# Key and query rounding, normalisation and gate factors on GpSimd, with the experts four slots apart

## The edit

The second copy of the key and query parts (the rounded one) moves from ScalarE to GpSimd, which makes it from the first, just ahead of its own subtraction. The normalisation after the mean and variance, and the product (tanh + 1) * g of an expert, move from VectorE to GpSimd; the latter becomes two instructions. The gate, up and down steps of the experts get regular slots, four apart from slot 24; a down step and the next expert's gate share a slot. The step count that plans the maxima around them is unchanged.

```diff
-for n, slot in enumerate((27, 28, 30, 32, 33, 34, 35, 36, 38, 40, 41, 42, 43, 45, 47, 48, 49, 50, 51, 53, 55, 56, 57, 58)):
-    BESIDE[0].setdefault(slot, []).append(f"{('gate', 'up', 'down')[n % 3]}{n // 3}")
+EXPERT_AT = {'gate': [24, 28, 32, 36, 40, 44, 48, 52], 'up': [27, 31, 35, 39, 43, 47, 51, 55], 'down': [28, 32, 36, 40, 44, 48, 52, 56]}
+for _name, _slots in EXPERT_AT.items():
+    for _e, _slot in enumerate(_slots):
+        BESIDE[0].setdefault(_slot, []).append(f"{_name}{_e}")
...
 # GpSimd
+            def normalise(t, site):
...
+                for q in range(QT):
+                    s = g.tensor_scalar(xn[:, site % 2, q, :], src[:, q, :], mv[:, site, q, 0:1], rstd[:, site, q:q + 1],
+                                        ALU.subtract, ALU.mult)
+                s.then_inc(xn_ready[site], 1)
...
             def split_keys(t, layer, c):
...
                 hold(act_free, t.act(f"key{layer}.{c}"))
+                if c == 0:
+                    hold(key_out, t.before(1 - layer, layer, COPIES, COPIES, BASE))
+                link(g.tensor_copy(rounded(kpart[0][:, s]), kpart[1][:, s]))
                 g.tensor_tensor(kpart[1][:, s], kpart[1][:, s], kpart[0][:, s], ALU.subtract).then_inc(kparts_ready, 1)
...
             def split_queries(t, which):
...
+                link(g.tensor_copy(rounded(qpart[:, w, 0, :]), qpart[:, w, 1, :]))
                 g.tensor_tensor(qpart[:, w, 1, :], qpart[:, w, 1, :], qpart[:, w, 0, :],
                                 ALU.subtract).then_inc(qparts_ready[which], 1)
...
+            def gate_factor(t, e):
+                hold(tg_ready, t.done(-3, NE, e + 1 + BASE))
+                link(g.tensor_scalar(tg, tg, 1.0, 1.0, ALU.add, ALU.mult))
+                g.tensor_tensor(tg, tg, gb, ALU.mult).then_inc(factor_ready, 1)
...
 # ScalarE
-                    a.copy(kpart[1][:, at:at + n], MS[:, 0:n])
-                    a.copy(rounded(kpart[0][:, at:at + n]), MS[:, 0:n]).then_inc(act_free, 1)
+                    a.copy(kpart[1][:, at:at + n], MS[:, 0:n]).then_inc(act_free, 1)
...
-                a.activation(qpart[:, which % 3, 1, :], MS[:, 0:T], ACT.Identity, bias=v)
-                a.activation(rounded(qpart[:, which % 3, 0, :]), MS[:, 0:T], ACT.Identity, bias=v).then_inc(act_free, 1)
+                a.activation(qpart[:, which % 3, 1, :], MS[:, 0:T], ACT.Identity, bias=v).then_inc(act_free, 1)
...
 # VectorE
-            def normalise(t, site):
...
-                dve.wait_ge(tg_ready, t.done(-3, NE, e + 1 + BASE))
-                link(v.scalar_tensor_tensor(out=tg, in0=tg, scalar=1.0, in1=gb, op0=ALU.add, op1=ALU.mult))
+                dve.wait_ge(factor_ready, t.done(-3, NE, e + 1 + BASE))
```

More of the change, by code:

```diff
@@ L511, in flamingo_gated_blocks @@
         self_scored = sem("self_scored")
-        mean_ready, rstd_ready, xn_ready = ([sem(f"{n}{i}") for i in range(4)] for n in ("mean_ready", "rstd_ready", "xn_ready"))
+        mean_ready, xn_ready = ([sem(f"{n}{i}") for i in range(4)] for n in ("mean_ready", "xn_ready"))
         nm_ready, nparts_ready = sem("nm_ready"), sem("nparts_ready")
@@ L519, in flamingo_gated_blocks @@
         a1_ready, a2_ready, sq_ready, h2_ready = sem("a1_ready"), sem("a2_ready"), sem("sq_ready"), sem("h2_ready")
-        e_ready, wts_ready, tg_ready = sem("e_ready"), sem("wts_ready"), sem("tg_ready")
+        e_ready, wts_ready, tg_ready, factor_ready = sem("e_ready"), sem("wts_ready"), sem("tg_ready"), sem("factor_ready")
         counted = [act_full, act_free, dve_full, dve_free, ctx_in, x_in, stored, kparts_ready, *kx_in, *q_in, *qparts_ready, quad_scored,
-                   self_scored, *mean_ready, *rstd_ready, *xn_ready, nm_ready, nparts_ready, *max_in,
+                   self_scored, *mean_ready, *xn_ready, nm_ready, nparts_ready, *max_in,
                    masked, probs_free, yt_ready, y_ready, *xb_ready, *ssq_ready, *rms_ready, a1_ready,
-                   a2_ready, sq_ready, h2_ready, e_ready, wts_ready, tg_ready]
+                   a2_ready, sq_ready, h2_ready, e_ready, wts_ready, tg_ready, factor_ready]
         key_rows = nc.dram_tensor("key_rows", [2, P, PRODUCTS, NK], F32, kind="Internal").ap()
@@ L757, in _ @@
             pool.wait_ge(dve_set, DVE_SET)
+            SOURCE = (x0, x1, x2, x3)
             OFF = (1, 0, -1, -2)
@@ L767, in rsqrt_norm @@
                 link(g.tensor_scalar(rstd[:, site, :], mv[:, site, :, 1], EPS_LN, 1.0, ALU.add, ALU.mult))
-                g.tensor_tensor(rstd[:, site, :], rstd[:, site, :], minus_half[:, 0:QT], ALU.pow).then_inc(rstd_ready[site], 1)
+                link(g.tensor_tensor(rstd[:, site, :], rstd[:, site, :], minus_half[:, 0:QT], ALU.pow))
+            def normalise(t, site):
+                readers = ((("xT1", 0), ("xT0", 1)), (("xT2", 0), ("xT2", 1)), (("xT0", 1), ("xT1", 1)), (("xT2", 1),))[site]
+                for name, back in readers:
+                    if t.has(name, back):
+                        hold(act_full, t.act(name, back))
+                        break
+                src = SOURCE[site]
+                for q in range(QT):
+                    s = g.tensor_scalar(xn[:, site % 2, q, :], src[:, q, :], mv[:, site, q, 0:1], rstd[:, site, q:q + 1],
+                                        ALU.subtract, ALU.mult)
+                s.then_inc(xn_ready[site], 1)
             def rsqrt_rms(t, site):
@@ L789, in split_queries @@
                 w = which % 3
+                user, back = ((3, -1), (1, 0), (2, 0), (0, 0))[which]
+                hold(q_out[user], t.done(back, COPIES) + BASE)
+                link(g.tensor_copy(rounded(qpart[:, w, 0, :]), qpart[:, w, 1, :]))
                 g.tensor_tensor(qpart[:, w, 1, :], qpart[:, w, 1, :], qpart[:, w, 0, :],
@@ L841, in _ @@
                         split_queries(t, ("qc0", "q0", "k0", "qc1").index(name))
-                    elif name[0:2] == "ln" and name[3] == "a":
-                        rsqrt_norm(t, int(name[2]))
+                    elif name[0:2] == "ln":
+                        (rsqrt_norm if name[3] == "a" else normalise)(t, int(name[2]))
+                    elif name[0:4] == "gate":
+                        gate_factor(t, int(name[4]))
                     elif name in ("xb0", "xb1"):
@@ L1212, in beside @@
                 elif name[0:2] == "ln":
-                    (norm_statistics if name[3] == "a" else normalise)(t, int(name[2]))
+                    if name[3] == "a":
+                        norm_statistics(t, int(name[2]))
                 elif name == "proj0":
```

## The computation

```python
x = x + tanh(g_xattn[0]) * xattn0(layernorm(x), ctx)      # causal self + cross attention
x = x + tanh(g_ffn[0])   * ffn0(layernorm(x))             # rmsnorm, quantise, relu^2
x = x + tanh(g_xattn[1]) * xattn1(layernorm(x), ctx)      # cross attention
x = x + tanh(g_ffn[1])   * experts1(layernorm(x))         # 8 experts, top 2
# experts1: g = x @ gate_w[e] + gate_b[e]; u = x @ up_w[e] + up_b[e]
#           y += p[e] * ((silu(g) * u) @ down_w[e] + down_b[e])
# silu(g) = 0.5 * g * (tanh(g / 2) + 1); the factor 0.5 is folded into down_w
```

## The kernel as it stood

| what | value |
|---|---|
| median of 3 runs | 3579.85 us (3568.36 to 3580.88) |
| profiled execution, its own time | 3577.46 us |
| its span in the trace | 3575.7 us |
| granted TensorE clock, mean of the span | 0.972 |
| busy TensorE (matmul) | 3186.3 us, 89% |
| busy VectorE | 2783.2 us, 78% |
| busy ScalarE | 2543.4 us, 71% |
| busy GpSimd | 492.3 us, 14% |
| chain that ended last, by engine | PE 56%, ACT 16%, DVE 13%, DMA 7%, issue 6%, POOL 1% |

### Its profile

One profiled execution on the slowest core, in us unless ns is written; L12 is line 12 of the kernel. 1 busy time (PEld: TensorE's weight loads), 2 busy tenths in 40 slices (PEclk: granted clock), 3 DMA queues, 4 the chain that ended last, 5 costly groups with the idle time before them and its releaser, 6 DMA issues.

```text
span 3575.7 us, 113629 instructions
## 1 busy us (share of the span) xinstructions
PE 3186.3 (89%) x46796; PEld 1742.7 (49%) x46796; DVE 2783.2 (78%) x4687; ACT 2543.4 (71%) x5345; POOL 492.3 (14%) x980
## 2 busy tenths in 40 slices
PE   3878999999999899999989999998998999999886
PEld 1444454544545455554545555454454545455443
DVE  4757888888888788888878788887887888888673
ACT  1666777777777777777777777777767777776672
POOL 2111111111011111111111111111111111110100
PEclk8899999999999999999999999999999999999997
DMA  5313424222242322323332242423223233232200
GB/s 160 101 39 93 118 79 117 86 88 69 78 116 85 108 88 57 106 78 107 94 108 76 52 120 71 117 86 102 55 83 111 85 108 94 69 82 78 83 12 4
DMA packets 126580, 309.55 MB, mean 87 GB/s; under 512 B 18116, under 2 KB 76152, under 8 KB 126072
## 3 DMA queue, kind: packets, MB, share of 16 engines
q1 hardware_dynamic: 126072, 302.29, 29.6%
HBM read 160.08 MB, written 142.15 MB: 85 GB/s over the span
## 4 chain that ended last, share of the span: by engine, by line
PE 56%; ACT 16%; DVE 13%; DMA 7%; issue 6%; SPq 1%; POOL 1%; ACTq 0%; POOLq 0%; DVEq 0%
PE PV L1380 16%; PE ST L1359 14%; ACT probs L946 9%; PE MX L1327 9%; DVE mx L1073 9%; PE ST L1308 8%; PE MX L1308 6%; DMA key_rows<-kpart 4%; ACT wide_a L992 2%; DMA QX<-max_rows 2%; DVE wide_b L1191 1%; PE MX L1339 1%; ACT ctxT L900 1%; PE MX L1333 1%; ACT kpart L906 1%
## 5 line engine op out<-in xcount | busy, mean ns | idle before, releaser
L946 ACT ACTIVATE probs<-ST 128x512 f32<-128x512 f32 (+2 forms) x3584 | 1916.0, 587 | 693.8 <-PE ST L1359 685.7
L1073 DVE TENSOR_REDUCE mx<-MX 128x2 f32<-128x804 f32 x2048 | 1965.4, 992 | 442.4 <-PE MX L1327 426.5
L1380 PE MATMUL PV<-probs,VX 128*9 128x256 f32 x13312 | 1050.3, 387 | 1.2 <-ACT probs L946 0.6
L1359 PE MATMUL ST<-QX,KX 64*128 64x256 f32 (+1 forms) x6656 | 797.9, 315 | 200.9 <-ACT probs L946 117.6
L1327 PE MATMUL MX<-KX,QX 62*128 62x402 f32 x4096 | 843.8, 401 | 68.1 <-DVE mx L1073 31.0
L1359 PEld LDWEIGHTS ST<-QX,KX 64*128 64x128 f32 (+1 forms) x6656 | 543.5, 184 | 556.7 <-ACT probs L946 436.0
L1327 PEld LDWEIGHTS MX<-KX,QX 62*128 62x128 f32 x4096 | 406.3, 187 | 373.6 <-DVE mx L1073 209.6
L1380 PEld LDWEIGHTS PV<-probs,VX 128*9 128x9 f32 x13312 | 198.0, 88 | 315.2 <-issue 229.3
L801 POOL CAST npart<-nm 128x8 fp32r<-128x8 f32 x192 | 50.1, 261 | 1213.4 <-DVE nm L1088 858.2
L814 POOL TENSOR_SCALAR_AFFINE_SELECT probs<-probs 128x512 f32<-128x512 f32 x128 | 81.4, 636 | 723.8 <-ACT probs L946 722.0
L992 ACT ACTIVATE wide_a<-ST,bias_gu 128x256 f32<-128x256 f32 x256 | 107.3, 471 | 102.9 <-PE ST L1308 102.9
(11 more groups left out here) (181 smaller groups left out, 2632.9 us busy)
## 6 DMA issues: line engine op xcount, KB each, us to landing
key_rows<-kpart SPq DMA_DIRECT2D x64, 1601.0 KB, 8.4
KX<-key_rows SPq DMA_DIRECT2D x256, 400.2 KB, 5.4
query_rows<-qpart SPq DMA_DIRECT2D x128, 256.0 KB, 2.7
QX<-query_rows SPq DMA_DIRECT2D x64, 256.0 KB, 4.1
ctx<-in_ctx SPq DMA_DIRECT2D x32, 384.0 KB
QS<-query_rows SPq DMA_DIRECT2D x32, 256.0 KB, 5.3
KS<-query_rows SPq DMA_DIRECT2D x32, 256.0 KB, 6.8
max_rows<-nT SPq DMA_DIRECT2D x384, 4.0 KB
```

The source lines that it names most:

```text
L946: a.activation(probs[0:rows, slot % P_RING, half * cols:(half + 1) * cols], act_bank(t, unit)[0:rows, 0:cols], ACT.Exp).then_inc(act_free, 1)
L1073: v.reduce_max(mx[:, k, first:first + QT * 4 + 1:QT * 4], banks[:, :, 0:MXW[n % 4]], AX_X).then_inc(dve_free, 1)
L1359: last = t_.matmul(banks[half][0:n, pair * (T - lo):(pair + 1) * (T - lo)], score_operand(keys, h, slice(tile * P, tile * P + n)), score_o ...
L1380: last = t_.matmul(PV[32 * j:32 * j + D + 1, lo:T], vals[0:n, tile, h, :], probs[0:n, k % P_RING, at * (T - lo):(at + 1) * (T - lo)], star ...
```

## Expected

TensorE was taken as the busiest engine (3186 of 3576 us), so only its waiting could be won. From 3580 us, 55 us won and 15 us lost to the late mask gave 3540 us, range 3490 to 3595 us.

## Timing with the edit

Run time went up by 1.7%.

The changed kernel takes 3635.14 us (median of 4 runs, 3630.28 to 3638.09) against 3574.11 us, a ratio of 1.0171 (95% interval 1.0140 to 1.0201). It is 61 us slower; 3540 us had been forecast.

A forecast was written before the change was run, and what follows sets the result against it.

The forecast's parts named there:

- TensorE's waiting is what can be won: TensorE, busy 3186 of 3576 us, loses no matmul; only its waiting, some 390 us in all, can be won.
- GpSimd was busy 14% and can hold the moved work: GpSimd has room for the moved work; a full key chunk's subtraction is the dear kind, 1.04 us on average.
- Rounding ahead of the subtraction lets the keys leave at about the same time: On GpSimd, rounding replaces a copy ahead of the same subtraction, so keys leave at about the same time.
- An expert's factor comes later, but its up step lies three slots on: In the expert slots, the factor is ready two instructions later, but its up step lies three slots on.
- The mask behind a gate factor in slot 28 costs some 15 us: Second slot of a self attention job: GpSimd's mask queues behind a gate factor, at most about 1 us in 16 turns.
- A quarter of 221 us, 55 us, comes back: Of 221 us taken from ScalarE and VectorE, only what lies on the path counts: a quarter, some 55 us.
- The four moved groups: Work taken from ScalarE (64.0 and 30.4 us) and from VectorE (88.1 and 38.9 us), 221 us together.
- The forecast's other side: In-order GpSimd delays masks, maxima parts, normalised tokens: 48 us more, a tenth of 221 us won, about 3620 us; slower 0.16.

The follow-up runs named there:

- both orders mended: Against the changed kernel, on GpSimd: feed forward normalisation before layer 0's second key chunk, gate factor behind the next self attention tile's mask; 3546.07 us, ratio 0.9910 to the kernel before.

## Review

### Why the prediction was wrong

The main cause of the measured 61 us is the place of one normalisation in GpSimd's queue. GpSimd normalises the tokens for the feed forward block only after a key chunk (cast and subtraction, 1.9 us). In 14 of the 16 turns ScalarE, which squares the result, waits 2.3 us for it (0.5 us in the kernel before), the exponentials behind it come late, TensorE stands 2.6 us (0.7 us before), and then its granted clock is 0.50 for 3 to 14 us, some 130 us over the execution; in the kernel before it stayed at 1.00 there. With only this normalisation moved ahead of the key chunk, on the same engine and no faster, the kernel took 3556.5 us in place of 3635.1. That is 79 us, or 5.6 us in each of the 14 turns, and more than the whole loss. With the early order no matmul group waits more than 0.6 us there in these turns, and the clock stays at 1.00. The traced executions of the two kernels lie 63 us apart: 38 us of that are TensorE's busy time, for the same matmuls, and 26 us its idle time. So by this rough split (the early order's traced execution was its slowest, 3567.0 us) the half clock behind the wait cost more than the wait. With the normalisation back on VectorE (3574.0 us, the whole loss gone) it was busy time almost alone: 48 us less, and 4 us less idle.

Point by point:

- *TensorE's waiting is what can be won.* True, but it was counted as idle time at one speed. Idle time grew by 14 us; TensorE's busy time grew by 39 us with no matmul added. The prediction had no term for the clock: it put at nothing what turned out to be the larger part.
- *GpSimd was busy 14% and can hold the moved work.* This is the step that failed. Over the span it can: it ended at 25%. But a share over the span says nothing of one slot where a cast, a subtraction and the normalisation meet, with a consumer waiting in order. The sum of 3540 us has no cost for a late normalisation; the runs put it at 79 us. The 1.04 us given for the subtraction of a full key chunk is also a mean over full and short chunks: a full one took 1.28 us.
- *Rounding ahead of the subtraction lets the keys leave at about the same time.* Nearly: from the start of ScalarE's copy to the end of the subtraction a full chunk took 2.6 us against 2.4 before, and the key transfers' share of the chain stayed 4%. But the added 0.61 us cast also holds up what follows in GpSimd's queue, and that was not priced.
- *An expert's factor comes later, but its up step lies three slots on.* Right (VectorE waits 12.3 us in all for factors), and the new slots are what makes it so: with the old slots and all else changed the kernel took 3802.2 us, with VectorE waiting 243.5 us for factors.
- *The mask behind a gate factor in slot 28 costs some 15 us.* Right in place, and of the right order in size: TensorE waits 1.2 us for that mask in 14 turns, and with the normalisation early, the mask put ahead of the factor won 10 us. But the factor as a whole cost more on GpSimd: back on VectorE it won 20 us beside the early normalisation, and 33 us without it. Where the rest went is not shown.
- *A quarter of 221 us, 55 us, comes back.* Too high. The four moved groups did take 221 us, but VectorE's and ScalarE's own busy time fell by 175 us only (118 and 57), in part because one copy overlaps the next (the second began 0.48 us after a first of 0.59). With both orders mended, all moved work still on GpSimd, the kernel took 3546.1 us, 32 us below the kernel before (3578.3 us); with VectorE forming the factor again 3536.5 us, 42 us below. The relief was there and was hidden by the stalls.

The forecast's other side had named masks, maxima parts and normalised tokens that come late, 3 us a turn and 3620 us in all. The kind of loss was right; it was thought unlikely and, without the clock, too small: 48 us, where the late normalisation alone cost 79.

That the new slots or the gate factors are by themselves what cost the 61 us is ruled out: with both kept and the one normalisation back on VectorE the loss was gone. What the slots alone are worth stays open, as the old ones bring the wait for factors. That GpSimd is too slow for this normalisation is ruled out by the early order, in which it takes as long.

The Trainium skill, "TensorE: Matmul & The Clock Gate", section "HAM oscillation — how this bites in real kernels", describes a wait between groups of matmuls after which the gate throttles and the next group starts cold. This trace agrees: 0.50 behind a wait of 2.58 us, and eight key matmuls in 1.93 us in place of 1.04. The waits of the page's example are for transfers, the ones here for ScalarE.

### What to carry to other kernels

Before work moves to an engine with room, look at the slot where it lands: what stands ahead of it in that engine's queue, who waits for its result, and whether that reader works in order with something critical behind. Then try a different order before a different engine; here one reordering was worth 79 us. Price a wait of TensorE of a few microseconds with the slow matmuls that may follow it: here, by a rough split, they cost more (38 us) than the waiting (26 us).

### What the runs showed of the hardware

- A wait of TensorE of 2.6 us ahead of the feed forward block was followed by half the granted clock in all 14 turns that had it, for 3.4 to 13.7 us, though TensorE was 95 to 100% busy in the turn read closely. Waits of 0.73 us (kernel before) and 1.24 us (normalisation back on VectorE) at the same place were followed by none, in 14 turns each.
- The length of the wait alone does not tell: the 1.2 us in which TensorE waits for the mask behind a gate factor was followed by 3.4 us at half the clock in 7 of 14 turns.
- GpSimd took 797 ns to normalise 128x128 (median; the scale and offset are columns, one per row) where VectorE took 346 ns on average, yet 617 ns for 128x512 with constants and 1278 ns for a product of two 128x512 tiles. The Trainium skill, "GPSIMD Engine Reference", section "4.1 Engine selection", puts operations of one tensor at roughly line rate and those of two at about half of VectorE's speed. For the product the trace agrees: 1278 ns against 688 ns for VectorE's fused form of it, which also read two tensors. The normalisation has one tensor and was 2.3 times slower than on VectorE, so here the measurement decides.
- With GpSimd busy 423 us more, VectorE's maxima kept their time (991 against 992 ns each).
